# Layer normalisation's reciprocal root as logarithm, exponential and a Newton step, and the ReLU on ScalarE, in a fused attention kernel

## The chip, the core and the metric

The kernel runs on one core of a Trainium2 chip. Its engines work side by side, each through its own list in order: TensorE (PE, with its weight loads shown apart as PEld), VectorE (DVE), ScalarE (ACT), GpSimd (POOL), and SyncE (SP), whose queue only starts transfers here. They wait for each other by semaphores. The metric is device time in microseconds (us), the median of several runs.

## The reference

For each of 16384 samples (50 rows of 64 numbers, f32) an attention of two heads is computed whose query weights depend on the sample's domain (8 of them), then a residual, a ReLU and a layer normalisation with the domain's scale and bias:

```
keys, values = x @ W_key, x @ W_Value;  querys = x @ W_Query[idx]
attn = softmax(q @ k.T / sqrt(32));     out = attn @ v + x @ W_Res
out  = relu(out)
mean = mean(out, -1);  var = mean((out - mean)**2, -1)
out  = (out - mean) * rsqrt(var + 1e-6) * gamma[idx] + beta[idx]
```

## The kernel before, in words

The samples are sorted by domain and worked on in chunks of ten. The engines run a software pipeline: a **round** is one pass of the variable `t` and has five **steps**, `u` = 0 to 4, one chunk entering in each. There are 330 rounds with new chunks (`t` = 5 to 334); the normalisation of finished samples trails behind (`t` = 12 to 341, in steps 0 to 4 of the same rounds), so that in the last rounds, after `t` = 334, only the trailing work is left. Everything is ordered by hand: each engine's function `body` lists, step by step, what that engine does, and it does it in that order. An instruction whose input is late holds all that stands behind it on its engine.

**TensorE**, in each step: the query product into `ps_t` (L706, needs the chunk's weights `a_sb`), attention times values into `ps_y` (L717), in steps 3 and 4 transposes of new input into `ps_xt` (L729), in steps 2 to 4 transposes of finished rows into `ps_bk` (L739), the scores `ps_s` (L748), the transposed softmax `ps_pt` (L758), the values `ps_v` (L765), and the residual, which opens the next `ps_y` (L772).

**VectorE**: sum and reciprocal of the exponentials (L535, L538), the ReLU from `ps_y` to `yt` (L545), row maximum `mx` and subtraction into `e_sb` (L558, L563), and of the normalisation: the centred rows `c_sb` (`centre`, L503 and L507, steps 2 to 4), the sums of squares (L515) and `lvar` (L569) in step 1, and `scaled` (L524), which multiplies the centred rows by `rstd` in two halves: half 0 in step 3, half 1 in step 0 of the next round.

**ScalarE**: `t_sb` from `ps_t` (L614), the squares (L603, step 0), `xint` (L623, step 1), `xt` from `ps_xt` (L635, steps 3 and 4), `pt_sb` from `ps_pt` (L642), the exponential (L646), and `vbd` from `ps_v` (L650).

**GpSimd**: the softmax's normalisation (L350) in every step, the row fetches `xin` (L321, step 3), the writes `out_y` (L362, step 1), the fetch of scale and bias `gb_sb` (L378, step 2), and in step 2, behind that, `rstd` by the power -0.5 in two instructions (L386). `affine` (L333, L337) applies scale and bias, half 0 in step 4 and half 1 in step 0.

**SyncE** starts, per step, the weights `a_sb` of a chunk (L259) and its two inputs `xbd` (L269). In step 0 it first waits, ahead of `xbd`, until both halves of the last round's `xt` are written (the semaphore of L635), and behind `xbd` it starts `yst` (L276), 625 KB of finished rows. So in its list `xt` of step 4 stands ahead of `xbd` of the next step 0, then `yst`, then `a_sb` of step 1. It runs ahead of TensorE as far as buffers allow.

Of the kernel before, what the change touches and what calls it, by code (L numbers as in the profile page):

```python
# [23 lines left out]
ALU = mybir.AluOpType  # L24
# [8 lines left out]
P = 128  # L33
# [52 lines left out]
def build(nc, x, ids, w_q, w_k, w_v, w_res, ln_scale, ln_bias, out):  # L86
# [12 lines left out]
    with ExitStack() as ctx:  # L99
# [56 lines left out]
        def scratch(n, parts=P):  # L156
# [41 lines left out]
            t_mm s_mm rt_mm v_mm pt_mm av_mm xt_mm bk_mm  # L198
            t_ev v_ev e_exp pt_ev xt_ev sq_done
            xc_done max_done sub_done sum_done rc_done y_ev  # L200
            lsum_done c_done lsq_done lvar_done n_done e_norm rstd_done x_idx_done o_idx_done g_idx_done pool_go
            gam_done o_done""".split()
        S = {n: sem(n) for n in names}
        a_in = [sem(f"a_in{b}") for b in range(U)]
# [77 lines left out]
        def _(pool):  # L282
            n = [0]

            def link(ins):
# [20 lines left out]
            link(nc.gpsimd.memset(mhalf[:, :], -0.5))  # L306
# [32 lines left out]
            def body(t, on):  # L339
                if "x0" in on:  # L340
                    x_list(0)
                    gather_x(0)
                for u in range(U):
                    if lagged(on, u, 2):

                        c, b = chunk(t, u, 2), (u - 2) % U
                        pool.wait_ge(S["rc_done"], c + 1)
                        v = e_sb[0:TOK, b, :].rearrange("p (g j) -> p g j", j=F)
                        r = sm[0:TOK, b, :].rearrange("p (g a) -> p g a", a=1).to_broadcast([TOK, 2 * PC, F])
                        nc.gpsimd.tensor_tensor(v, v, r, ALU.mult).then_inc(S["e_norm"], 1)  # L350
# [15 lines left out]
                    if u == 1 and "ln" in on:  # L366
                        k = t - 12
                        pool.wait_ge(S["g_tab_in"], PC * 16)
                        ge(pool, S["g_in"], k * 16)
                        nc.gpsimd.tensor_copy(g_idx[:, :], g_tab[:, bass.ds(k // ITS, 1)]  # L370
                                              ).then_inc(S["g_idx_done"], 1)
                    if u == 2 and "ln" in on:

                        k = t - 12
                        pool.wait_ge(S["g_idx_done"], k + 1)
                        ge(pool, S["o_done"], k * GQ)
                        pool.sem_inc(S["pool_go"], 1)
                        pool.indirect_dma_start(  # L378
                            gb_sb[:, :, :].rearrange("p a e -> p (a e)"), None, gb_tab,
                            bass.IndirectOffsetOnAxis(g_idx[:, 0:1], 0),  # L380
                            bounds_check=D - 1, oob_is_err=False).then_inc(S["g_in"], 16)
                        pool.wait_ge(S["lvar_done"], k + 1)
                        ge(pool, S["n_done"], k * 2)
                        for s in range(2):
                            r = slice(s * FI, (s + 1) * FI)
                            nc.gpsimd.tensor_tensor(rstd[0:NP, r], lvar[0:NP, r],  # L386
                                                    mhalf[0:NP, :].to_broadcast([NP, FI]), ALU.pow
                                                    ).then_inc(S["rstd_done"], 1)
                    if u == 2 and "x" in on:
# [13 lines left out]
        def _(dve):  # L403
# [113 lines left out]

            def scaled(k, s):

                dve.wait_ge(S["rstd_done"], (k + 1) * 2)  # L520
                ge(dve, S["o_done"], (k - 1) * GQ + s + 1)
                r = rstd[0:NP, :].rearrange("p (f s) -> p f s", s=2)[:, :, s:s + 1].to_broadcast([NP, FI, E])
                c = c_sb[0:NP, bass.ds(k % 2, 1), :, s, :].rearrange("p a f e -> p (a f) e")
                nc.vector.tensor_tensor(n_sb[0:NP, s, :, :], c, r, ALU.mult).then_inc(S["n_done"], 1)  # L524

            def body(t, on):
                k = t - 12
                for u in range(U):
                    sv = ps_s[0:TOK, 0:W].rearrange("p (g j) -> p g j", j=F)
                    if lagged(on, u, 2):  # L530
# [8 lines left out]
                    if lagged(on, u, 4):  # L539

                        c = chunk(t, u, 4)
                        dve.wait_ge(S["av_mm"], c + 1)
                        if u == 4 and "y_full" in on:
                            dve.wait_ge(S["y_in"], (t - 10) // ITS * (ITS * 16))
                        nc.vector.tensor_scalar(yt[:, :, pairs(c)], ps_y[:, 0:HW_].rearrange("p (q f) -> p f q", q=PC),  # L545
                                                0.0, None, ALU.max).then_inc(S["y_ev"], 1)
                    if u == 0 and "out" in on:
                        scaled(t - 13, 1)
                    if u == 1 and "ln" in on:
                        squares(k, 0)  # L550
                    if u == 3 and "ln" in on:
                        scaled(k, 0)
                    if lagged(on, u, 1):

# [10 lines left out]
                    if u == 1 and "ln" in on:  # L565
                        squares(k, 1)
                        dve.wait_ge(S["lsq_done"], (k + 1) * 2)
                        ge(dve, S["rstd_done"], k * 2)
                        nc.vector.tensor_scalar(lvar[0:NP, :], lsq[0:NP, :], float(E * E), EPS * E * E,  # L569
                                                ALU.mult, ALU.add).then_inc(S["lvar_done"], 1)  # L570
                    if u >= 2 and "bk" in on:
                        centre(t - 11, u - 2)

            over(dve, {"front": FRONT, "seventh": (6, 7), "lag": LAG,
                       "y_full": (15, NI + 5), "bk": BK, "ln": LN, "first ln": (12, 13), "out": OUT}, body)

        @block.scalar
        def _(act):

            act.wait_ge(S["wt_ps"], 1)  # L580
            nc.scalar.activation(wqt.rearrange("p d o -> p (d o)"), ps_t[0:E, 0:D * E], ACT.Copy
                                 ).then_inc(S["act_c"], 1)
# [25 lines left out]
            def body(t, on):  # L608
                for u in range(U):
                    if "front" in on:  # L610
                        c, b = chunk(t, u), BUF3[u]
                        act.wait_ge(S["t_mm"], c + 1)
                        ge(act, S["s_mm"], c - AGO3[u] + 1)
                        nc.scalar.activation(t_sb[:, b, :, :, :],  # L614
                                             ps_t[:, 0:W].rearrange("p (h q i) -> p q h i", h=H, q=PC),
                                             ACT.Copy).then_inc(S["t_ev"], 1)
                    if "ln" in on and u == 0:
                        square(t - 12, 0)
                        square(t - 12, 1)
# [18 lines left out]
                    if lagged(on, u, 3):  # L638
                        c, b = chunk(t, u, 3), BUF3[(u - 3) % U]
                        act.wait_ge(S["pt_mm"], c + 1)  # L640
                        ge(act, S["av_mm"], c - AGO3[(u - 3) % U] + 1)
                        nc.scalar.activation(pt_sb[0:TOK, b, :], ps_pt[0:TOK, 0:W], ACT.Copy).then_inc(S["pt_ev"], 1)  # L642
                    if lagged(on, u, 1):
                        c, b = chunk(t, u, 1), (u - 1) % U
                        act.wait_ge(S["sub_done"], c + 1)
# [154 lines left out]
```

## Time and profile before

| | |
|---|---|
| median of 3 runs | 8633.13 us (8631.03 to 8640.19) |
| the profiled execution, its own time | 8651.08 us |
| its span, first to last instruction | 8649.3 us |
| busy: PE / PEld | 8207.7 us (95%) / 7232.0 us (84%) |
| busy: DVE / ACT / POOL | 6844.8 (79%) / 5432.7 (63%) / 6995.5 us (81%) |
| mean granted TensorE clock | 0.986 |

An engine's busy time is the sum of its instructions' spans. Matmuls overlap, and their ends are modelled, so that starts are the better measure on TensorE. In the rows, "x" with a number counts merged instructions, and a bracket at the end of a line is the engine's idle time just before it and what ended that ("issue" where nothing that the profile shows was waited for). The profiled execution took 18 us more than the median.

### The profile page before, as it was taken

Reading aid. Unit: us, or ns where it says so; the run is one execution under the profiler, and the core shown is the slowest. Engines: PE = TensorE matmul, PEld = TensorE weight load, DVE = VectorE, ACT = ScalarE, POOL = GpSimd, SP = SyncE. Lnnn points to the kernel's source line nnn. Section 1 sums busy time; section 2 is a strip of 40 time slices with the busy share of each in tenths; the row PEclk is TensorE's granted clock in tenths of the full one; section 3 lists DMA queues with packets and bytes.
Section 4 is the critical chain, followed back from the end, with each engine's and each line's share of the span. In section 5 each row is a group of like instructions: output and inputs, shape, how many; then the busy total and the mean of one; then the engine's idle time right before and its main releaser. Section 6 shows DMA issues by size and latency. Waiting matters only on the chain.

```text
span 8649.3 us, 285142 instructions
## 1 busy us (share of the span) xinstructions
PE 8207.7 (95%) x91083; PEld 7232.0 (84%) x91083; DVE 6844.8 (79%) x12202; ACT 5432.7 (63%) x9935; POOL 6995.5 (81%) x6288
## 2 busy tenths in 40 slices
PE   6999999999999999999999999999999999999994
PEld 5888888888888888888888888888888888888883
DVE  6688888888878888788888887878888888888885
ACT  2666666666666666666666666666666666666662
POOL 1588888888888888888888888888888888888886
PEclk8999999999999999999999999999999999999996
DMA  2444444444444444444444444444444444444442
GB/s 47 109 130 129 130 129 128 130 129 130 132 126 132 126 132 129 129 129 129 129 129 130 129 132 127 132 126 133 127 131 129 130 129 129 129 128 130 128 120 67
DMA packets 1899855, 1080.88 MB, mean 125 GB/s; under 512 B 1600560, under 2 KB 1811896, under 8 KB 1899827
## 3 DMA queue, kind: packets, MB, share of 16 engines
q1 hardware_dynamic: 1783667, 639.34, 28.9%
q0 software_dynamic: 116160, 441.18, 17.7%
q8 instruction: 16, 0.26, 0.0%
q14 instruction: 12, 0.10, 0.0%
HBM read 238.21 MB, written 216.28 MB: 53 GB/s over the span
## 4 chain that ended last, share of the span: by engine, by line
POOL 36%; issue 27%; DVE 21%; PE 10%; DVEq 3%; POOLq 2%; DMA 1%; ACT 0%; SPq 0%; ACTq 0%
POOL rstd L386 14%; POOL n_sb L333 6%; DVE n_sb L524 5%; DVE mx L558 5%; POOL o_sb L337 5%; POOL out_y L362 5%; DVE lsum L503 5%; POOL gb_sb L378 4%; PE ps_s L748 4%; PE ps_bk L739 3%; DVE sm L535 2%; DVE c_sb L507 2%; DVEq L524 1%; POOL g_idx L370 1%; DVEq L83 1%
## 5 line engine op out<-in xcount | busy, mean ns | idle before, releaser
L350 POOL TENSOR_TENSOR e_sb<-e_sb,sm 100x500 f32<-100x500 f32 x1650 | 1683.8, 1020 | 756.0 <-DVE sm L538 755.9
L646 ACT ACTIVATE e_sb<-e_sb 100x500 f32<-100x500 f32 x1650 | 1023.2, 620 | 1456.7 <-DVE e_sb L563 1456.6
L706 PE MATMUL ps_t<-xt,a_sb 128*128 (+1 forms) x6600 | 1694.3, 379 | 191.2 <-DMA a_sb<-a_tab 190.3
L748 PE MATMUL ps_s<-xbd,t_sb 128*100 128x100 f32 x16500 | 1783.7, 256 | 0.0
L765 PE MATMUL ps_v<-wv,xbd 128*100 128x64 f32 x16500 | 1682.7, 249 | 0.0
L642 ACT ACTIVATE pt_sb<-ps_pt 100x500 f32<-100x500 f32 x1650 | 969.0, 587 | 1095.1 <-PE ps_pt L758 808.3
L748 PEld LDWEIGHTS ps_s<-xbd,t_sb 128*100 128x100 f32 x16500 | 1610.3, 168 | 37.6
L706 PEld LDWEIGHTS ps_t<-xt,a_sb 128*128 128x128 f32 x6600 | 1229.4, 190 | 436.9 <-issue 304.9
L765 PEld LDWEIGHTS ps_v<-wv,xbd 128*100 128x100 f32 x16500 | 1591.2, 168 | 0.0
L717 PEld LDWEIGHTS ps_y<-pt_sb,vbd 100*64 100x64 f32 x33000 | 1096.6, 137 | 531.4 <-issue 530.7
L650 ACT ACTIVATE vbd<-ps_v,vmask 100x320 f32<-100x320 f32 x3300 | 1532.5, 515 | 2.0 <-PE ps_v L765 2.0
L558 DVE TENSOR_REDUCE mx<-ps_s 100x10 f32<-100x500 f32 x1650 | 1108.5, 672 | 440.4 <-PE ps_s L748 439.5
L524 DVE TENSOR_TENSOR n_sb<-c_sb,rstd 125x640 f32<-125x640 f32 x660 | 909.4, 1378 | 507.0 <-POOL rstd L386 503.1
L717 PE MATMUL ps_y<-pt_sb,vbd 100*64 100x50 f32 x33000 | 1305.4, 226 | 0.0
L386 POOL TENSOR_TENSOR rstd<-lvar,mhalf 125x10 f32<-125x10 f32 x660 | 1294.3, 1974 | 10.0
L535 DVE TENSOR_REDUCE sm<-e_sb 100x10 f32<-100x500 f32 x1650 | 1101.5, 668 | 244.0 <-ACT e_sb L646 244.0
L333 POOL TENSOR_TENSOR n_sb<-n_sb,gb_sb 125x640 f32<-125x640 f32 x660 | 1014.2, 1537 | 266.9 <-DVE n_sb L524 266.9
L563 DVE TENSOR_TENSOR e_sb<-ps_s,mx 100x500 f32<-100x500 f32 x1650 | 1119.4, 678 | 56.5
L337 POOL TENSOR_TENSOR o_sb<-n_sb,gb_sb 125x640 f32<-125x640 f32 x660 | 1019.7, 1545 | 74.7
L772 PE MATMUL ps_y<-xt,wres 128*128 (+1 forms) x3300 | 1059.1, 403 | 2.1 <-DVE yt L545 2.1
L758 PE MATMUL ps_pt<-ident,e_sb 100*100 100x100 f32 x8250 | 984.8, 249 | 0.0
L614 ACT ACTIVATE t_sb<-ps_t 128x500 f32<-128x500 f32 x1650 | 967.3, 586 | 13.5 <-PE ps_t L706 13.4
(99 smaller groups left out, 9738.8 us busy)
## 6 DMA issues: line engine op xcount, KB each, us to landing
a_sb<-a_tab SPq DMA_DIRECT2D x1650, 128.0 KB, 2.1
xbd<-xt SPq DMA_DIRECT2D x3300, 62.5 KB, 2.2
yst<-yt SPq DMA_DIRECT2D x330, 625.0 KB, 4.0
xin<-in_x,x_idx POOLq DMA_INDIRECT x660, 4.1
out_y<-o_sb,o_idx POOLq DMA_INDIRECT x660
gb_sb<-gb_scratch,g_idx POOLq DMA_INDIRECT x330, 3.7
xt<-in_w_q SPq DMA_DIRECT2D x1, 128.0 KB, 3.0
g_tab<-gdom_scratch SPq DMA_DIRECT2D x5, 6.4 KB
```

The lines of the kernel that those rows point to most:

```text
L333: nc.gpsimd.tensor_tensor(nv, nv, gam, ALU.mult).then_inc(S["gam_done"], 1)
L337: nc.gpsimd.tensor_tensor(ov, nv, bet, ALU.add).then_inc(S["o_done"], 1)
L350: nc.gpsimd.tensor_tensor(v, v, r, ALU.mult).then_inc(S["e_norm"], 1)
L386: nc.gpsimd.tensor_tensor(rstd[0:NP, r], lvar[0:NP, r], mhalf[0:NP, :].to_broadcast([NP, FI]), ALU.pow).then_inc(S["rstd_done"], 1)
L524: nc.vector.tensor_tensor(n_sb[0:NP, s, :, :], c, r, ALU.mult).then_inc(S["n_done"], 1)
L535: nc.vector.tensor_reduce(out=sm[0:TOK, b, :], in_=e_sb[0:TOK, b, :].rearrange("p (g j) -> p g j", j=F), axis=AX_X, op=ALU.add).then_inc(S ...
L558: nc.vector.tensor_reduce(out=mx[0:TOK, b, :], in_=sv, axis=AX_X, op=ALU.max).then_inc(S["max_done"], 1)
L650: last = nc.scalar.activation(vbd[0:TOK, b, :, :, s, :], ps_v[0:TOK, 0:PC * E].rearrange("p (q h d) -> p q h d", q=PC, h=H), ACT.Copy, sca ...
L706: last = nc.tensor.matmul(ps_t[:, h * HW_:(h + 1) * HW_], a_sb[:, u, h, :, :].rearrange("p s e -> p (s e)"), xt[:, pairs(c), :].rearrange( ...
L717: last = nc.tensor.matmul(ps_y[h * E:(h + 1) * E, q * F:(q + 1) * F], vbd[0:TOK, b, q, h, :, :].rearrange("p s d -> p (s d)"), pt_sb[0:TOK ...
L748: last = nc.tensor.matmul(ps_s[0:TOK, q * TOK:(q + 1) * TOK], t_sb[:, BUF3[b], q, :, :].rearrange("p h i -> p (h i)"), xbd[:, b, q, :, :]. ...
L765: last = nc.tensor.matmul(ps_v[0:TOK, q * E:(q + 1) * E], xbd[:, b, q, :, :].rearrange("p s j -> p (s j)"), wv[:, :], start=True, stop=True)
```

## The change

Three things change. First, `rstd` is no longer a power on GpSimd. VectorE writes, right behind `lvar`, a second small tensor `lhalf` (minus half of the same sum); ScalarE takes in step 2 a logarithm of `lvar` and the exponential of minus half of that (`rs0`); GpSimd makes in step 3, behind the softmax's normalisation and ahead of the row fetches, one Newton step from it in four small instructions, each waiting for the one before. Second, `scaled` of half 0 goes from VectorE's step 3 to its step 4. Third, the ReLU goes from VectorE to ScalarE, in every step right behind `t_sb`. A table set that holds logarithm and exponential is chosen at the start.

```diff
 # GpSimd, step 2 -> step 3
-                        pool.wait_ge(S["lvar_done"], k + 1)
-                        for s in range(2):
-                            nc.gpsimd.tensor_tensor(rstd[0:NP, r], lvar[0:NP, r],
-                                                    mhalf[0:NP, :].to_broadcast([NP, FI]), ALU.pow
+                    if u == 3 and "ln" in on:
+                        pool.wait_ge(S["lhalf_done"], k + 1)
+                        pool.wait_ge(S["rs0_done"], k + 1)
+                        nc.gpsimd.tensor_tensor(a, v, y, ALU.mult).then_inc(S["nw_done"], 1)
+                        pool.wait_ge(S["nw_done"], k * 3 + 1)
+                        nc.gpsimd.tensor_tensor(b, a, y, ALU.mult).then_inc(S["nw_done"], 1)
+                        pool.wait_ge(S["nw_done"], k * 3 + 2)
+                        nc.gpsimd.tensor_tensor(c, b, three2[0:NP, :].to_broadcast([NP, 2 * FI]), ALU.add).then_inc(S["nw_done"], 1)
+                        pool.wait_ge(S["nw_done"], k * 3 + 3)
+                        nc.gpsimd.tensor_tensor(r, y, c, ALU.mult).then_inc(S["rstd_done"], 1)
 # VectorE
-                        nc.vector.tensor_scalar(yt[:, :, pairs(c)], ps_y[:, 0:HW_].rearrange("p (q f) -> p f q", q=PC),
-                                                0.0, None, ALU.max).then_inc(S["y_ev"], 1)
-                    if u == 3 and "ln" in on:
+                    if u == 4 and "ln" in on:
                         scaled(k, 0)
+                        nc.vector.tensor_scalar(lhalf[0:NP, :], lsq[0:NP, :], -0.5 * E * E, -0.5 * EPS * E * E,
+                                                ALU.mult, ALU.add).then_inc(S["lhalf_done"], 1)
 # ScalarE
+            nc.scalar.preload_act_table_set("natural_log_exp_and_others")
+                    if lagged(on, u, 4):
+                        act.wait_ge(S["av_mm"], c + 1)
+                        nc.scalar.activation(yt[:, :, pairs(c)], ps_y[:, 0:HW_].rearrange("p (q f) -> p f q", q=PC),
+                                             ACT.Relu).then_inc(S["y_ev"], 1)
+                    if "ln" in on and u == 2:
+                        act.wait_ge(S["lvar_done"], k + 1)
+                        nc.scalar.activation(lln[0:NP, :], lvar[0:NP, :], ACT.Ln).then_inc(S["ln_done"], 1)
+                        act.wait_ge(S["ln_done"], k + 1)
+                        nc.scalar.activation(rs0[0:NP, :], lln[0:NP, :], ACT.Exp, scale=-0.5
+                                             ).then_inc(S["rs0_done"], 1)
```

VectorE's list in the body of the main loop, from the sum of step 3 to the subtraction of step 4, before (line numbers of the kernel before):

```order
L535 TENSOR_REDUCE sm<-e_sb 100x10
L538 RECIPROCAL sm<-sm 100x10
L545 ISA
L545 TENSOR_SCALAR yt<-ps_y 128x50x5
L83 ISA
L524 ISA
L524 TENSOR_TENSOR n_sb<-c_sb,rstd 125x640
L556 REGISTER_ALU
L558 TENSOR_REDUCE mx<-ps_s 100x10
L563 TENSOR_TENSOR e_sb<-ps_s,mx 100x500
```

and now, from the same sum on (line numbers of the changed kernel; L549 and L552 are the sum and the reciprocal, L564 and L569 maximum and subtraction, L517 and L521 `centre`, L538 `scaled`):

```order
L549 TENSOR_REDUCE sm<-e_sb 100x10
L552 RECIPROCAL sm<-sm 100x10
L562 REGISTER_ALU
L83 REGISTER_ALU
L564 TENSOR_REDUCE mx<-ps_s 100x10
L569 TENSOR_TENSOR e_sb<-ps_s,mx 100x500
L513 REGISTER_ALU
L517 TENSOR_REDUCE lsum<-ps_bk 125x6
L521 ISA
L521 SCALAR_TENSOR_TENSOR c_sb<-ps_bk,lsum 125x384
L549 TENSOR_REDUCE sm<-e_sb 100x10
L552 RECIPROCAL sm<-sm 100x10
```

Between the reciprocal of step 3 and its maximum, the ReLU and `scaled` are gone; `scaled` (with its wait for `rstd`) now stands behind the last row shown, in step 4.

ScalarE's list in the same loop, step 4, before:

```order
L614 ACTIVATE t_sb<-ps_t 128x500
L627 REGISTER_ALU
L635 ISA
L635 ACTIVATE xt<-ps_xt 128x125x5
L642 ACTIVATE pt_sb<-ps_pt 100x500
```

and now (L622 `t_sb`, L631 the ReLU, L651 `xt`, L658 `pt_sb`):

```order
L622 ACTIVATE t_sb<-ps_t 128x500
L631 ISA
L631 ACTIVATE yt<-ps_y 128x50x5
L643 REGISTER_ALU
L651 ISA
L651 ACTIVATE xt<-ps_xt 128x125x5
L658 ACTIVATE pt_sb<-ps_pt 100x500
```

The ReLU, which waits for L717 of the same step, stands ahead of `xt`, for which SyncE waits.

## Rows read from the trace of the kernel before

**Rows 1.** Stretch table: us, busy (count) per engine, granted clock, DMA share, GB/s.
```profile
3000.00:4000.00 1000.00, 970.27 (x10860) 856.85 (x10861) 806.11 (x1422) 649.18 (x1185) 835.32 (x751) 1.00 0.48 130
```
**Rows 2.** Waits, whole run: who waited for whom, us in total, times, longest.
```profile
DVE n_sb L524 <- POOL rstd L386: 503.1, 330, 9.6
```
**Rows 3.** Timeline, one round: start us, us, engine, line, op, tiles, count, idle before.
```profile
5006.63 1.11 PE L706 MATMUL ps_t<-xt,a_sb 128*128 x4 [0.54 <-DMA a_sb<-a_tab]
...
5022.72 0.76 PE L729 MATMUL ps_xt<-ident,xint 125*128 125x125 f32 x5
...
5024.15 0.78 ACT L635 ACTIVATE xt<-ps_xt 128x625 f32 x1
...
5027.09 0.63 SPq L276 DMA_DIRECT2D yst<-yt  x1
...
5028.62 0.52 SPq L259 DMA_DIRECT2D a_sb<-a_tab  x1
...
5031.91 1.11 PE L706 MATMUL ps_t<-xt,a_sb 128*128 x4 [0.65 <-DMA a_sb<-a_tab]
```
**Rows 4.** The same timeline, VectorE, ScalarE and GpSimd in steps 3 and 4.
```profile
5015.27 3.92 POOL L386 TENSOR_TENSOR rstd<-lvar,mhalf 125x10 f32<-125x10 f32 x2
...
5017.50 0.22 DVE L538 RECIPROCAL sm<-sm 100x10 f32<-100x10 f32 x1
...
5018.42 1.04 PE L748 MATMUL ps_s<-xbd,t_sb 128*100 128x100 f32 x10
...
5019.49 1.51 DVE L524 TENSOR_TENSOR n_sb<-c_sb,rstd 125x640 f32<-125x640 f32 x1 [1.29 <-POOL rstd L386]
...
5020.92 0.67 DVE L558 TENSOR_REDUCE mx<-ps_s 100x10 f32<-100x500 f32 x1
...
5021.99 0.79 PE L717 MATMUL ps_y<-pt_sb,vbd 100*64 100x50 f32 x20
...
5022.31 1.00 POOL L321 DMA_INDIRECT xin<-in_x,x_idx  x1 [0.30 <-issue]
5022.33 0.62 ACT L646 ACTIVATE e_sb<-e_sb 100x500 f32<-100x500 f32 x1 [1.82 <-DVE e_sb L563]
...
5023.68 0.58 ACT L614 ACTIVATE t_sb<-ps_t 128x500 f32<-128x500 f32 x1
```
**Rows 5.** Timeline of a round before any normalisation runs.
```profile
311.29 0.76 PE L729 MATMUL ps_xt<-ident,xint 125*128 125x125 f32 x5
312.24 0.76 ACT L635 ACTIVATE xt<-ps_xt 128x625 f32 x1 [0.80 <-PE ps_xt L729]
```
**Rows 6.** Groups by line and shape: busy us, mean ns | idle before, releaser.
```profile
L350 POOL TENSOR_TENSOR e_sb<-e_sb,sm 100x500 f32<-100x500 f32 x1650 | 1683.8, 1020 | 756.0 <-DVE sm L538 755.9
...
L614 ACT ACTIVATE t_sb<-ps_t 128x500 f32<-128x500 f32 x1650 | 967.3, 586 | 13.5 <-PE ps_t L706 13.4
...
L314 POOL COPY x_idx<-idx_tab 128x2 int32 x324 | 56.6, 175 | 19.4 <-ACT xint L623 19.4
...
L589 ACT ACTIVATE a_tab<-ps_xt 64x64 f32<-64x64 f32 x16 | 2.6, 212 | 0.7 <-PE ps_xt L691 0.6
```
**Rows 7.** One line's instructions (first row: 3000 to 6000 us): ns min/median/max, first, last start.
```profile
L386 POOL TENSOR_TENSOR rstd<-lvar,mhalf x236: 1947/1976/2006, 3014.7 to 5981.8; 125x10 f32<-125x10 f32 x118
```
**Rows 8.** Transfers of one line, us to landing (min/median/max): the row fetches L321.
```profile
DMA to landing us min/median/max: 3.6/4.1/6.2
```
**Rows 9.** Timeline around 5233 to 5240 us, one round later than the others.
```profile
5233.73 1.11 PE L706 MATMUL ps_t<-xt,a_sb 128*128 x4 [0.57 <-DMA a_sb<-a_tab]
...
5239.55 1.04 POOL L362 DMA_INDIRECT out_y<-o_sb,o_idx  x1 [2.69 <-issue]
```
**Rows 10.** Timeline of the last rounds, where TensorE gets no new chunks.
```profile
8604.32 3.92 POOL L386 TENSOR_TENSOR rstd<-lvar,mhalf 125x10 f32<-125x10 f32 x2
...
8608.54 0.83 DVE L524 TENSOR_TENSOR n_sb<-c_sb,rstd 125x640 f32<-125x640 f32 x1 [8.56 <-POOL rstd L386]
...
8623.00 3.93 POOL L386 TENSOR_TENSOR rstd<-lvar,mhalf 125x10 f32<-125x10 f32 x2
```

More of the change, by code:

```diff
@@ L119, in build @@
         vmask = sb("vmask", [P, 2])
-        mhalf = sb("mhalf", [P, 1])
+        three2 = sb("three2", [P, 1])
         idx_tab = sb("idx_tab", [P, NI * 2], I32)
@@ L145, in build @@
         lvar = sb("lvar", [P, 2 * FI])
+        lhalf = sb("lhalf", [P, 2 * FI])
+        lln = sb("lln", [P, 2 * FI])
+        rs0 = sb("rs0", [P, 2 * FI])
+        nw1 = sb("nw1", [P, 2 * FI])
+        nw2 = sb("nw2", [P, 2 * FI])
+        nw3 = sb("nw3", [P, 2 * FI])
         rstd = sb("rstd", [P, 2 * FI])
@@ L200, in build @@
             xc_done max_done sub_done sum_done rc_done y_ev
-            lsum_done c_done lsq_done lvar_done n_done e_norm rstd_done x_idx_done o_idx_done g_idx_done pool_go
+            lsum_done c_done lsq_done lvar_done lhalf_done ln_done rs0_done nw_done n_done e_norm rstd_done x_idx_done o_idx_done g_idx_done pool_go
             gam_done o_done""".split()
@@ L305, in _ @@
                                 allow_small_or_imprecise_dtypes=True))
-            link(nc.gpsimd.memset(mhalf[:, :], -0.5))
+            link(nc.gpsimd.memset(three2[:, :], 1.5))
             link(nc.gpsimd.memset(xin[:, :, :, :], 0.0))
@@ L381, in body @@
                             bounds_check=D - 1, oob_is_err=False).then_inc(S["g_in"], 16)
-                        pool.wait_ge(S["lvar_done"], k + 1)
-                        ge(pool, S["n_done"], k * 2)
-                        for s in range(2):
-                            r = slice(s * FI, (s + 1) * FI)
-                            nc.gpsimd.tensor_tensor(rstd[0:NP, r], lvar[0:NP, r],
-                                                    mhalf[0:NP, :].to_broadcast([NP, FI]), ALU.pow
-                                                    ).then_inc(S["rstd_done"], 1)
                     if u == 2 and "x" in on:
@@ L392, in body @@
                         x_list(t + 1)
+                    if u == 3 and "ln" in on:
+                        k = t - 12
+                        v, y, r = lhalf[0:NP, :], rs0[0:NP, :], rstd[0:NP, :]
+                        a, b, c = nw1[0:NP, :], nw2[0:NP, :], nw3[0:NP, :]
+                        pool.wait_ge(S["lhalf_done"], k + 1)
[6 more added lines that the diff above has]
+                        pool.wait_ge(S["nw_done"], k * 3 + 3)
+                        ge(pool, S["n_done"], k * 2)
+                        nc.gpsimd.tensor_tensor(r, y, c, ALU.mult).then_inc(S["rstd_done"], 1)
                     if u == 3 and "x" in on:
@@ L518, in scaled @@
             def scaled(k, s):
-                dve.wait_ge(S["rstd_done"], (k + 1) * 2)
+                dve.wait_ge(S["rstd_done"], k + 1)
                 ge(dve, S["o_done"], (k - 1) * GQ + s + 1)
@@ L538, in body @@
                         nc.vector.reciprocal(sm[0:TOK, b, :], sm[0:TOK, b, :]).then_inc(S["rc_done"], 1)
[L539 to L544, printed above, removed]
-                        nc.vector.tensor_scalar(yt[:, :, pairs(c)], ps_y[:, 0:HW_].rearrange("p (q f) -> p f q", q=PC),
-                                                0.0, None, ALU.max).then_inc(S["y_ev"], 1)
                     if u == 0 and "out" in on:
@@ L567, in body @@
                         dve.wait_ge(S["lsq_done"], (k + 1) * 2)
-                        ge(dve, S["rstd_done"], k * 2)
+                        ge(dve, S["rstd_done"], k)
                         nc.vector.tensor_scalar(lvar[0:NP, :], lsq[0:NP, :], float(E * E), EPS * E * E,
                                                 ALU.mult, ALU.add).then_inc(S["lvar_done"], 1)
+                        nc.vector.tensor_scalar(lhalf[0:NP, :], lsq[0:NP, :], -0.5 * E * E, -0.5 * EPS * E * E,
+                                                ALU.mult, ALU.add).then_inc(S["lhalf_done"], 1)
                     if u >= 2 and "bk" in on:
                         centre(t - 11, u - 2)
-            over(dve, {"front": FRONT, "seventh": (6, 7), "lag": LAG,
-                       "y_full": (15, NI + 5), "bk": BK, "ln": LN, "first ln": (12, 13), "out": OUT}, body)
+            over(dve, {"front": FRONT, "seventh": (6, 7), "lag": LAG, "bk": BK, "ln": LN, "first ln": (12, 13), "out": OUT}, body)
         @block.scalar
         def _(act):
+            nc.scalar.preload_act_table_set("natural_log_exp_and_others")
             act.wait_ge(S["wt_ps"], 1)
@@ L616, in body @@
                                              ACT.Copy).then_inc(S["t_ev"], 1)
+                    if lagged(on, u, 4):
+                        c = chunk(t, u, 4)
+                        act.wait_ge(S["av_mm"], c + 1)
+                        if u == 4 and "y_full" in on:
+                            act.wait_ge(S["y_in"], (t - 10) // ITS * (ITS * 16))
+                        nc.scalar.activation(yt[:, :, pairs(c)], ps_y[:, 0:HW_].rearrange("p (q f) -> p f q", q=PC),
+                                             ACT.Relu).then_inc(S["y_ev"], 1)
                     if "ln" in on and u == 0:
@@ L642, in body @@
                         nc.scalar.activation(pt_sb[0:TOK, b, :], ps_pt[0:TOK, 0:W], ACT.Copy).then_inc(S["pt_ev"], 1)
+                    if "ln" in on and u == 2:
+                        k = t - 12
+                        act.wait_ge(S["lvar_done"], k + 1)
+                        ge(act, S["rs0_done"], k)
+                        nc.scalar.activation(lln[0:NP, :], lvar[0:NP, :], ACT.Ln).then_inc(S["ln_done"], 1)
+                        act.wait_ge(S["ln_done"], k + 1)
+                        ge(act, S["rstd_done"], k)
+                        nc.scalar.activation(rs0[0:NP, :], lln[0:NP, :], ACT.Exp, scale=-0.5
+                                             ).then_inc(S["rs0_done"], 1)
                     if lagged(on, u, 1):
@@ L656, in _ @@
             over(act, {"first": (0, 1), "xt": XT, "front": FRONT, "seventh": (6, 7),
-                       "lag": LAG, "ln": LN, "first ln": (12, 13)}, body)
+                       "lag": LAG, "y_full": (15, NI + 5), "ln": LN, "first ln": (12, 13)}, body)
         @block.tensor
```

## The prediction

> **What bounds the kernel now.** I read the stretch table first. Between 3000 and 4000 us TensorE is busy for 970 of 1000 us, ScalarE for 649, GpSimd for 835, VectorE for 806, and the granted clock is 1.00, the 2.4 GHz level [rows 1]. So there is room on every engine but TensorE, and the question is what TensorE still waits for. The waits name VectorE's `scaled` behind `rstd`: 503 us in 330 rounds, 1.5 us each [rows 2].
>
> The timeline of one round says how that gets to TensorE [rows 3]. L706 of step 1 starts at 5006.63 and, one round later, at 5031.91: a round is **25.28 us**. Both times it starts late, since its weights `a_sb` land late (the bracket: 0.54 and 0.65 us of waiting for that transfer). I follow the loop in three parts:
> - L706 at 5006.63 to the transposes L729 of step 4 at 5022.72: 16.09 us, all TensorE's own work.
> - L729 to ScalarE's `xt` (L635) at 5024.15: 1.43 us.
> - `xt` to L706 of the next step 1 at 5031.91: 7.76 us. SyncE waits for `xt`, then starts `xbd`, `yst` (5027.09) and `a_sb` (5028.62), which lands 3.3 us later, behind `yst`.
>
> The middle part is the slack one. Before any normalisation runs, the same `xt` starts 312.24 − 311.29 = 0.95 us after L729 with ScalarE idle [rows 5]: that is the transposes' own 0.76 and 0.2 to start. In the steady round it comes 0.48 later because ScalarE's queue is late, and the reason stands in [rows 4]: GpSimd's two powers run from 5015.27 to 5019.19, `scaled` waits for them and ends at 5021.0, while the scores for the maximum had been ready at 5018.42 + 1.04 = 5019.46. The maximum starts at 5020.92, 1.46 late, the exponential at 5022.33 after 1.82 of idling, `t_sb` at 5023.68, and `xt` behind it.
>
> **The change part by part.** *The power goes, `scaled` moves.* VectorE's step 3 then holds nothing that waits for `rstd`. The maximum of step 3 starts when the scores are there, 5019.50 instead of 5020.92, so subtraction, exponential, `vbd` and `t_sb` come 1.42 earlier, `t_sb` at about 5022.26. `xt` then waits for the transposes alone: 5022.72 + 0.95 = 5023.67. The round becomes 16.09 + 0.95 + 7.76 = **24.80**, that is 0.48 less. More isn't to be had: of the 1.42 us, 0.94 ends as idling on ScalarE, since the transposes are late next.
>
> *The ReLU on ScalarE.* It stands between `t_sb` and `xt`. Its input L717 ends at 5021.99 + 0.79 = 5022.78 [rows 4]; with the 0.2 to start it runs from about 5022.98. Its length lies between a copy of 64 columns (212 ns) and one of 500 (586 ns) [rows 6]; by a line between these, 250 columns take 0.37. I take 0.40, since source and target are strided. It ends at 5023.38, before `xt` can start at 5023.67: nothing on the path. Even 0.586 ends at 5023.57. Its cover, the wait for the transposes, would be gone from 0.7 us on, and each further 0.1 us would cost 33 us in all. In the other steps ScalarE gains 0.4 us of work; with 649 of 1000 us busy, 16.4 per round, it gets 5 × 0.4 + 2 × 0.2 (logarithm and exponential, 20 columns each, at the row of 64) = 2.4 more: 18.8 of 24.8. The Trainium skill speaks against this move: "ScalarE: Activation LUTs", Rules for kernel authors, puts relu on VectorE. Its price, 186 ns + 0.833 ns for each of 250 columns, an estimate of 0.39, would leave the sum as it is; no run here shows a ReLU on ScalarE.
>
> *Logarithm and exponential.* They delay step 2's exponential by 0.4 to 0.5. VectorE's sum of step 3 comes behind it, and the maximum of step 3 waits for scores until 5019.46, while the reciprocal ends at 5017.72 [rows 4]: 1.7 us of cover.
>
> *The Newton step.* Four instructions of 20 columns on GpSimd; the nearest rows are a copy of 2 columns (175 ns) and the softmax's product of 500 (1020 ns) [rows 6]. I take 0.2 each, near the small one, plus 0.1 for each wait: 1.2 us. GpSimd reaches step 3's softmax when the reciprocal is done, 5017.8 (now 5019.3), ends it at 5018.8, and has `rstd` by 5020.0. The row fetches then start a little earlier than now, the second at 5021.6 instead of 5022.31. VectorE comes to `scaled` in step 4 at about 5023.0, 3 us after `rstd`. `scaled` takes 0.83 alone and 1.51 beside GpSimd's product [rows 4, 10]; at 1.5 it ends at 5024.6, when the scores of step 4 are ready too: no loss. `lhalf`, one instruction of 20 columns on VectorE, lies in front of step 2, whose maximum waits for TensorE; I cost it at nothing, and at 0.3 us at most of that cover.
>
> *How many rounds.* The normalisation overlaps new chunks for `t` = 12 to 334, 323 rounds: 323 × 0.48 = **155 us**.
>
> *Late rounds.* Nine ordinary rounds take (5233.73 − 5006.63) / 9 = 25.23 each [rows 3, 9]. Over 118 pairs of powers, from 3014.7 to 5981.8 less the 1.98 of the last pair's first, the mean is 25.34 [rows 7]. The difference comes from rounds such as that of 5239.55, where the write `out_y` starts only after 2.69 us of idling [rows 9], and all behind it on GpSimd, `rstd` with it, is late by 2 us or more. That is 0.11 × 323 = 36 us. With 3 us between `rstd` and `scaled` it would no longer reach VectorE, but it still delays the row fetches; I count half, **18 us**, and 0 to 36 for the range.
>
> *The last rounds.* Without chunks a round is GpSimd's own list, 8623.00 − 8604.32 = 18.7 us [rows 10], with both powers (3.92) in it. They shrink to 1.2, a gain of 2.7. `centre` of step 3 no longer stands behind `scaled`, which is worth up to 1.5 more. Seven rounds at 3.5: **25 us**.
>
> The sum against the profiled execution's own time: 8651 − 155 − 18 − 25 = 8453. It took 18 us more than the median of the runs, which I take off again: **8435 us**, 2.3% less than 8633.
>
> **The rivals.** *GpSimd's row fetches meet `yst` (slower).* The second fetch lands 4.1 us after its start [rows 8], now at 5026.4, ahead of `yst` at 5027.09 [rows 3, 4]. After the change I put it at 5025.7 against 5026.6 for `yst`, a gap of 0.9. If each Newton instruction cost as much as the product of 500 columns (1.02), the fetches would start 3.3 us later than I put them and run beside `yst` and `a_sb` for 2.4 us; at an equal share of the transfer engines `a_sb` lands 1.2 to 2.4 later. The round is then 26.0 to 27.2, the time 8633 + 323 × (0.72 to 1.92) − 25 = 8840 to 9230. It decides from about 0.55 us per Newton instruction, where 0.5 to 1 us of overlap eats the 0.48. For it: small instructions on GpSimd have one row only, and ten columns of the power took 1.98. Against: that is the power's price, not a product's.
>
> *ScalarE's list gets late elsewhere (half of the gain).* The squares of step 0 and `xint` of step 1 each get a ReLU that waits for L717 ahead of them. I see about 1 us of cover, as TensorE needs `pt_sb` only in the next step. If that is short by 0.25 us per round, the gain is 0.23 × 323 = 74, plus 25: 8534. Between 8500 and 8610.
>
> *The transfers set the round anyway (no change).* If `a_sb` lands when other traffic allows it and not 7.76 us after `xt`, the 0.48 turns into a longer landing; only the last rounds gain: some 8610, at the edge of what can be told from no change.
>
> *The change doesn't do what it says:* if `rstd` came later than 5023, VectorE would wait in step 4 instead. It needs 3 us of error in the Newton step, and then the first rival holds already.
>
> **How the numbers follow.** Forecast (8385 to 8500) 70%; half of the gain 14%; no change 5%; slower 11%, the fetches most of it. What a measurement of this kernel can tell from no change is about 0.2%, 17 us. Range: below, all 36 of the late rounds and a landing 0.1 us quicker (32 us) give 8385; above, it takes in most of the half gain, to 8560. Faster 0.84, same 0.05, slower 0.11.
>
> **What would show it.** Right: L635 of step 4 starts 0.95 after L729; the maximum of step 3 carries a wait for the scores instead of `rstd`; the round is 24.8 and L706 of step 1 still waits for `a_sb`, by some 0.5 us less. Wrong: a ReLU above 0.7 us in front of `xt`; Newton instructions above 0.5 us; a second fetch that lands behind the start of `yst`; more than 7.8 us from `xt` to L706; new idle time in front of L717.

## The result, and the profile after

The changed kernel takes **8423.03 us** (median of 4 runs, 8416.7 to 8424.91) against 8636.66 of the kernel before in the same session (4 runs, 8631.03 to 8643.56): a ratio of **0.9751 [0.9734, 0.9768]**. The forecast was 8435, its range 8385 to 8560. The profiled execution of the changed kernel took 8423.83 us, 0.8 more than the median.

Line numbers move in the changed kernel: the query product L706 is L731, the transposes L729 are L754, `xt` L635 is L651, `t_sb` L622, the ReLU L631, `scaled` L538, the maximum L564, the Newton step L399 to L406, the row fetches L327, SyncE's `xbd` L275, `yst` L282, `a_sb` L265.

The chain of work that ended last, followed back from the last instruction and summed by engine (a q at the end marks an engine's queue), from the profile page, first of the kernel before, then of the changed one:

```profile
POOL 36%; issue 27%; DVE 21%; PE 10%; DVEq 3%; POOLq 2%; DMA 1%; ACT 0%; SPq 0%; ACTq 0%
...
PE 68%; DMA 12%; SPq 11%; issue 4%; ACT 3%; DVE 1%; POOL 1%; ACTq 0%; POOLq 0%; DVEq 0%
```

In the changed kernel GpSimd has 1% of it. What TensorE still meets is transfers and SyncE's queue (SPq), which is the loop that the prediction followed. In the kernel before, GpSimd and VectorE hold the chain, and transfers have 1%: the page names another loop than the prediction's, and the later experiments come back to it. The stretch table, in the same stretch and columns as [rows 1]:

```profile
3000.00:4000.00 1000.00, 983.26 (x11131) 876.39 (x11130) 742.18 (x1294) 753.23 (x1496) 741.13 (x851) 1.00 0.49 133
```

ScalarE has 104 us more of 1000 than before, VectorE 64 and GpSimd 94 less, TensorE 13 more. The waits that answer to [rows 2], and TensorE's for `a_sb` and for the centred rows `c_sb`, which are made from `ps_bk` and let TensorE fill that again (us in total, times, longest), before:

```profile
PEld ps_bk L739 <- DVE c_sb L507: 193.7, 333, 9.9
...
PE ps_t L706 <- DMA a_sb<-a_tab: 190.3, 312, 2.2
```

and after:

```profile
DVE n_sb L538 <- POOL rstd L406: 39.7, 7, 8.3
...
PE ps_t L731 <- DMA a_sb<-a_tab: 138.1, 321, 2.2
...
PEld ps_bk L764 <- DVE c_sb L521: 60.7, 15, 7.8
```

503 us of waiting for `rstd` in 330 rounds have become 39.7 in 7, all in the last rounds. TensorE's wait for `a_sb` is left, 0.43 us in each of 321 rounds, where it had been 0.61. Its wait for `c_sb`, 133 us less, is gone from all rounds but the last. The timeline of one round, as [rows 3, 4]:

```profile
5002.73 0.22 POOL L399 TENSOR_TENSOR nw<-lhalf,rs 125x20 f32<-125x20 f32 x1
5003.32 0.68 DVE L564 TENSOR_REDUCE mx<-ps_s 100x10 f32<-100x500 f32 x1 [1.67 <-PE ps_s L773]
5003.63 0.23 POOL L406 TENSOR_TENSOR rstd<-rs,nw 125x20 f32<-125x20 f32 x1
...
5005.94 1.01 POOL L327 DMA_INDIRECT xin<-in_x,x_idx  x1 [0.30 <-issue]
5006.10 0.59 ACT L622 ACTIVATE t_sb<-ps_t 128x500 f32<-128x500 f32 x1
...
5006.45 0.75 PE L754 MATMUL ps_xt<-ident,xint 125*128 125x125 f32 x5
...
5006.78 0.82 DVE L538 TENSOR_TENSOR n_sb<-c_sb,rstd 125x640 f32<-125x640 f32 x1
5006.84 0.42 ACT L631 ACTIVATE yt<-ps_y 128x250 f32 x1 [0.15 <-issue]
5006.97 1.52 POOL L356 TENSOR_TENSOR e_sb<-e_sb,sm 100x500 f32<-100x500 f32 x1
...
5007.40 0.76 ACT L651 ACTIVATE xt<-ps_xt 128x625 f32 x1
...
5010.33 0.63 SPq L282 DMA_DIRECT2D yst<-yt  x1
...
5011.85 0.52 SPq L265 DMA_DIRECT2D a_sb<-a_tab  x1
...
5015.14 1.11 PE L731 MATMUL ps_t<-xt,a_sb 128*128 x4 [0.47 <-DMA a_sb<-a_tab]
```

The maximum of step 3 waits for its scores, no longer for `rstd`. `xt` starts at 5007.40, **0.95** after the transposes (1.43 in [rows 3, 4]), and L731 of step 1 7.74 after `xt` (7.76 before). The length of a round comes from the first and last start of one line between 3000 and 6000 us (columns as in [rows 7]):

```profile
L406 POOL TENSOR_TENSOR rstd<-rs,nw x122: 228/230/233, 3001.3 to 5992.4; 125x20 f32<-125x20 f32 x122
```

(5992.4 − 3001.3) / 121 = **24.72 us**, against 25.34 before.

### The profile page after: what moved, and what is told of

It is laid out like the page before. It is cut to its first block, busy times and chain, and to the rows that moved or that the text cites. A ratio compares the mean times of both kernels' runs of the same rounds, so it can differ in the third digit from the quotient of the medians.

```text
span 8421.7 us, 288439 instructions
## 1 busy us (share of the span) xinstructions
PE 8107.8 (96%) x91083; PEld 7204.0 (86%) x91083; DVE 6155.1 (73%) x10882; ACT 6153.4 (73%) x12245; POOL 6049.8 (72%) x6948
## 4 chain that ended last, share of the span: by engine, by line
PE 68%; DMA 12%; SPq 11%; issue 4%; ACT 3%; DVE 1%; POOL 1%; ACTq 0%; POOLq 0%; DVEq 0%
PE ps_t L731 15%; PE ps_s L773 12%; PE ps_y L742 11%; DMA a_sb<-a_tab 11%; PE ps_v L790 10%; PE ps_y L797 6%; PE ps_xt L754 5%; PE ps_pt L783 5%; SPq L275 5%; PE ps_bk L764 3%; SPq L282 3%; ACT xt L651 3%; SPq L264 2%; PE ps_y L695 0%; ACTq L651 0%
## 5 line engine op out<-in xcount | busy, mean ns | idle before, releaser
L356 POOL TENSOR_TENSOR e_sb<-e_sb,sm 100x500 f32<-100x500 f32 x1650 | 1850.2, 1121 | 1251.7 <-DVE sm L552 1243.4
L564 DVE TENSOR_REDUCE mx<-ps_s 100x10 f32<-100x500 f32 x1650 | 1115.2, 676 | 1538.4 <-PE ps_s L773 1426.0
L731 PE MATMUL ps_t<-xt,a_sb 128*128 (+1 forms) x6600 | 1695.2, 379 | 139.0 <-DMA a_sb<-a_tab 138.1
L658 ACT ACTIVATE pt_sb<-ps_pt 100x500 f32<-100x500 f32 x1650 | 968.5, 587 | 818.7 <-PE ps_pt L783 735.1
L731 PEld LDWEIGHTS ps_t<-xt,a_sb 128*128 128x128 f32 x6600 | 1228.7, 190 | 387.6 <-issue 256.0
L549 DVE TENSOR_REDUCE sm<-e_sb 100x10 f32<-100x500 f32 x1650 | 1101.1, 667 | 244.0 <-ACT e_sb L671 244.0
L569 DVE TENSOR_TENSOR e_sb<-ps_s,mx 100x500 f32<-100x500 f32 x1650 | 1119.0, 678 | 56.8
L622 ACT ACTIVATE t_sb<-ps_t 128x500 f32<-128x500 f32 x1650 | 967.4, 586 | 8.0 <-PE ps_t L731 7.9
L327 POOL DMA_INDIRECT xin<-in_x,x_idx x660 | 688.3, 1043 | 327.4 <-issue 322.1
L538 DVE TENSOR_TENSOR n_sb<-c_sb,rstd 125x640 f32<-125x640 f32 x660 | 791.4, 1199 | 122.2 <-issue 64.2
```

Of the source, the lines that this page charges most:

```text
L549: nc.vector.tensor_reduce(out=sm[0:TOK, b, :], in_=e_sb[0:TOK, b, :].rearrange("p (g j) -> p g j", j=F), axis=AX_X, op=ALU.add).then_inc(S ...
L564: nc.vector.tensor_reduce(out=mx[0:TOK, b, :], in_=sv, axis=AX_X, op=ALU.max).then_inc(S["max_done"], 1)
L569: nc.vector.tensor_tensor(e_sb[0:TOK, b, :].rearrange("p (g j) -> p g j", j=F), sv, m, ALU.subtract).then_inc(S["sub_done"], 1)
L731: last = nc.tensor.matmul(ps_t[:, h * HW_:(h + 1) * HW_], a_sb[:, u, h, :, :].rearrange("p s e -> p (s e)"), xt[:, pairs(c), :].rearrange( ...
```

## Experiments

Each ratio is to the kernel before, run on the same chip in the same job.

**One line of the change alone.** The kernel before, with `scaled` of half 0 moved and nothing else; power and ReLU stay:

```diff
-                    if u == 3 and "ln" in on:
+                    if u == 4 and "ln" in on:
                         scaled(k, 0)
```

> The kernel before with one edit: scaled of half 0 goes from VectorE's step 3 to its step 4; the power and the ReLU stay where they were. My theory (what costs is that VectorE waits for rstd ahead of the maximum of step 3; the power itself is hidden once nothing waits for it): the power is done 4 us before step 4, so xt of step 4 starts 0.95 us after L729, the round falls from 25.23 to 24.7-24.8, and the time to 8430-8480. Rival (GpSimd's 3.9 us of power are what has to go): the round stays above 25.1, the time at 8600-8640.

Measured: 8448.53 us, 0.978 [0.9763, 0.9796]. Its timeline (lines of the kernel before):

```profile
5010.90 0.75 PE L729 MATMUL ps_xt<-ident,xint 125*128 125x125 f32 x5
...
5011.85 0.77 ACT L635 ACTIVATE xt<-ps_xt 128x625 f32 x1 [0.81 <-PE ps_xt L729]
...
5019.58 1.10 PE L706 MATMUL ps_t<-xt,a_sb 128*128 x4 [0.47 <-DMA a_sb<-a_tab]
```

Again 0.95 and 7.73, with the power still in. The moved line alone takes off 184.6 of the 213.6 us (8633.08 − 8448.53, against the whole change's 8636.66 − 8423.03). In the stretch of [rows 7] the round is 24.76. The last rounds take about 17.6 us each here (18.7 before, [rows 10]), 15.8 in the changed kernel.

**The cheaper root without the move.** The changed kernel with `scaled` back in step 3 and the ReLU back on VectorE:

```diff
+                        nc.vector.tensor_scalar(yt[:, :, pairs(c)], ..., 0.0, None, ALU.max).then_inc(S["y_ev"], 1)
-                    if u == 4 and "ln" in on:
+                    if u == 3 and "ln" in on:
                         scaled(k, 0)
-                        nc.scalar.activation(yt[:, :, pairs(c)], ..., ACT.Relu).then_inc(S["y_ev"], 1)
```

> The changed kernel with the other two parts undone: logarithm, exponential and Newton step stay, scaled of half 0 is back in step 3 and the ReLU back on VectorE. My theory: rstd comes 2.2 us after the reciprocal of step 3, about 0.7 us later than the power gave it, and scaled, 0.8 instead of 1.5 us long, ends when it did; the round stays at 25.2-25.4, only the last rounds gain: 8600-8650. Rival (the cheaper root is the gain): a round of 24.7-24.9 and 8430-8490.

Measured: 8638.32 us, 1.0001 [0.9991, 1.001], no gain. GpSimd's softmax and VectorE in step 3:

```profile
5021.99 1.02 POOL L356 TENSOR_TENSOR e_sb<-e_sb,sm 100x500 f32<-100x500 f32 x1 [2.29 <-DVE sm L552]
...
5024.50 0.83 DVE L538 TENSOR_TENSOR n_sb<-c_sb,rstd 125x640 f32<-125x640 f32 x1 [2.12 <-POOL rstd L406]
...
5025.24 0.67 DVE L572 TENSOR_REDUCE mx<-ps_s 100x10 f32<-100x500 f32 x1
```

The Newton step is short, but it stands behind the softmax of its step, and so `scaled` and the maximum behind it still wait for `rstd`. In this place 1.1 us of GpSimd's time in place of 3.9 bring nothing. The place is part of that result: GpSimd idles for 2.29 us ahead of that softmax, and `rs0` had been ready since 5019.91, so by these starts a Newton step ahead of the softmax would have been done before VectorE came to `scaled`. No run tried that order.

**The ReLU back on VectorE**, the rest of the change kept (the two ReLU lines of the diff above):

> The changed kernel with the ReLU back on VectorE. My theory: the ReLU was hidden on either engine; in step 4 it makes scaled and the maximum 0.4 us later, which no one waits for: a round of 24.7-24.75 and 8415-8440, the same as the changed kernel. Rival (the ReLU's move carries a share): 8480-8600.

Measured: 8422.06 us, 0.9751 [0.9735, 0.9768], the same as with the ReLU on ScalarE. The Trainium skill ("ScalarE: Activation LUTs", Rules for kernel authors) puts relu on VectorE; in this kernel neither engine sets the round and it makes no difference. Its 0.412 us on ScalarE agree with the estimate of 0.39 worked out from that page.

This run and the first experiment have the same order and the ReLU on VectorE, and differ by the root alone: 26 us (8448.53 − 8422.06). Half of that is the round, 24.76 against 24.72, (5994.7 − 3003.5) / 121, and half the last rounds. So the cheaper root is worth little here, but not nothing.

**Is it ScalarE's order ahead of `xt`?** Extra ReLUs into a scratch tile, right ahead of each true one, one more and then two more per step:

```diff
+                        nc.scalar.activation(junk[:, u, :, :], ps_y[:, 0:HW_].rearrange("p (q f) -> p f q", q=PC),
+                                             ACT.Relu)
                         nc.scalar.activation(yt[:, :, pairs(c)], ..., ACT.Relu).then_inc(S["y_ev"], 1)
```

> The changed kernel with every ReLU on ScalarE done twice, the first into a tile that no one reads. My theory (0.7 us of cover ahead of xt in step 4): the second ReLU ends about 0.3 us behind the transposes' release, xt of step 4 starts 1.2-1.3 us after L754 instead of 0.95, the round grows by the same, to 25.0, the time to 8490-8550. Rival A (ScalarE has room, no effect): 8415-8435. Rival B (ScalarE's list as a whole gets late, in step 0 or 1 as well): above 8600.

> The changed kernel with three ReLUs on ScalarE in each step (two of them into a scratch tile), one more than the run with two. In that run the second ReLU started 0.28 us after the first, and ended at 5025.14, where xt started at once, 0.94 us after its transposes: the cover was used up to the last hundredth. If that reading holds, a third ReLU starts 0.28 us later again and nothing hides it: the round grows from 24.69 to 24.97, and the time by 323 x 0.28 = 90 us to about 8500 (8470 to 8520), with xt 1.2 us after L754's successor line. The rival, that ScalarE's order in front of xt does not set the loop at all, gives 8400 to 8425.

Measured: 8409.9 us with two, 0.9738 [0.9722, 0.9754]; 8449.62 with three, 0.978 [0.9764, 0.9796]. Both missed the numbers written down. Step 4 with two:

```profile
5024.20 0.75 PE L757 MATMUL ps_xt<-ident,xint 125*128 125x125 f32 x5
...
5024.45 0.38 ACT L632 ACTIVATE junk<-ps_y 128x250 f32<-128x250 f32 x1
...
5024.73 0.41 ACT L634 ACTIVATE yt<-ps_y 128x250 f32 x1
...
5025.14 0.77 ACT L654 ACTIVATE xt<-ps_xt 128x625 f32 x1
```

and with three:

```profile
5024.19 0.75 PE L759 MATMUL ps_xt<-ident,xint 125*128 125x125 f32 x5
...
5024.44 0.38 ACT L632 ACTIVATE junk<-ps_y 128x250 f32<-128x250 f32 x1
...
5024.72 0.37 ACT L634 ACTIVATE junk<-ps_y 128x250 f32<-128x250 f32 x1
...
5024.98 0.42 ACT L636 ACTIVATE yt<-ps_y 128x250 f32 x1
5025.25 0.77 ACT L656 ACTIVATE xt<-ps_xt 128x625 f32 x1
```

A ReLU of 0.37 to 0.42 us holds the next instruction for 0.26 to 0.28 only. With two, `xt` still starts 0.94 after the transposes: it could have started 0.28 after the last ReLU, at 5025.01, so 0.13 of cover is left. The third ReLU takes 0.27; `xt` now starts 1.06 after the transposes, 0.12 late, and 0.12 × 323 = 39 us, where 8449.62 − 8409.9 = 39.7 were measured (36 by the ratios, since the two ran in different jobs); the mean round goes from 24.69 to 24.82. So the loop runs through `xt` on ScalarE, and from the point where the cover ends each 0.1 us costs what the prediction said (33 us in all). That two ReLUs are 13 us *faster* than one isn't explained: the intervals of the two ratios overlap, but the round too is shorter, 24.69 against 24.72, and nothing in the rows says why.

**`yst` one step later.** If the loop is xt, `yst`, `a_sb`, it opens when SyncE starts `yst` behind `a_sb` of step 1:

```diff
 # SyncE
-                    if u == 0 and "bk" in on:
+                    if u == 1 and "bk" in on:
```

> The changed kernel with one edit on SyncE: the start of yst goes from step 0 to step 1, behind the weights and inputs of step 1. My theory (the loop from xt over yst to a_sb sets the round): a_sb of step 1 is started 1.5 us earlier and lands in 2.1 instead of 3.3 us, before TensorE wants it; its 0.8 us of waiting per round go, the round falls to 23.9-24.0 and the time to 8160-8230. Rival (TensorE's own work sets the round already, or the later yst holds up the transposes of step 2): 8380-8440.

Measured: **8202.36 us, 0.9499 [0.9483, 0.9515]**, faster than both kernels. The same stretch of 1000 us as above:

```profile
3000.00:4000.00 1000.00, 1000.00 (x11444) 904.63 (x11443) 760.44 (x1331) 764.68 (x1539) 760.22 (x873) 1.00 0.50 137
```

TensorE is never idle in it, of its waits for `a_sb` 2.2 us are left in the whole run, and a round is 24.04 us: (5976.8 − 3019.9) / 123 by `rstd`. TensorE's own work is now the bound, and has 97% of the chain on the profile page.

**The rival: fetches that meet `yst`.** The changed kernel with the row fetches moved from GpSimd's step 3 to step 4, so that they start about where the first rival had put them:

```diff
-                    if u == 3 and "x" in on:
+                    if u == 4 and "x" in on:
```

> The changed kernel with one edit on GpSimd: the two row fetches go from step 3 to step 4, behind the softmax's product and ahead of the scale. The second fetch then starts some 4 us later, at about the time of yst, and runs beside yst and a_sb. Rival of the prediction (equal shares of the transfer engines): a_sb of step 1 lands 1.7-3.5 us later, the round is 26.4-28, the time 8950-9500. The other view (the engines, busy for half of the time, have room): a_sb lands at most 0.3 later, a round of 24.7-25.0, the time 8420-8520.

Measured: **10245.1 us, 1.1865 [1.1845, 1.1885]**, beyond both numbers. One step of the timeline:

```profile
5001.03 1.01 POOL L327 DMA_INDIRECT xin<-in_x,x_idx  x1 [0.30 <-issue]
...
5001.33 0.63 SPq L282 DMA_DIRECT2D yst<-yt  x1
...
5002.85 0.87 SPq L265 DMA_DIRECT2D a_sb<-a_tab  x1
...
5008.87 1.96 PE L731 MATMUL ps_t<-xt,a_sb 128*128 x4 [3.20 <-DMA a_sb<-a_tab]
...
5016.51 1.01 PE L731 MATMUL ps_t<-xt,a_sb 128*128 x4
```

and two stretches of it (columns as in [rows 1]):

```profile
5000.00:5008.00 8.00, 5.67 (x63) 4.82 (x61) 6.83 (x12) 6.16 (x12) 7.52 (x6) 1.00 0.83 203
5009.00:5017.00 8.00, 8.00 (x54) 7.03 (x55) 2.81 (x6) 4.10 (x7) 4.14 (x6) 0.58 0.57 161
```

The rival's mechanism is real: with the fetches beside `yst`, L731 starts 6.0 us after `a_sb` is issued, not 3.3. That is 3.20 of idling on TensorE in place of 0.47. But it has a second price, which the steady rounds of neither kernel showed: behind that idling the granted clock is 0.58 on average for 8 us, near the lower level (0.5, 1.2 GHz), and the query product takes 1.96 where it had taken 1.01 to 1.11. From L731 of step 1 to that of step 2 pass 7.64 us, where the changed kernel takes 4.48 (5015.14 to 5019.62). So 2.73 of longer waiting and 3.16 behind it at the lower clock, 5.9 in this round; the mean round went from 24.72 to 30.46, 5.74 more.

**What limits the kernel before once `yst` is out of the way.** The same line of SyncE in the kernel before, alone, and with `scaled` moved:

> The kernel before with the start of yst in step 1 and nothing else. My theory (0.48 us of the change's gain was the wait for a_sb, so that it goes without the change too): xt stays late, but a_sb lands in time in spite of it; what is left of VectorE's wait for rstd is the 0.3 us of TensorE waiting for c_sb in step 4: a round of 24.3-24.5 and 8290-8370. Rival (rstd sets the round by itself, through GpSimd's list): above 25 and 8550.

> The kernel before with two edits in the order alone: scaled of half 0 in step 4, and the start of yst in step 1. The power stays on GpSimd, the ReLU on VectorE. My theory (the power hides): a round of 24.0-24.1 and 8210-8240, 10 to 30 us above the changed kernel with the later yst, mostly from the last rounds. Rival (GpSimd, 21.2 of 24 us busy, becomes the bound): a round above 24.3, 8300 or more.

Measured: 8563.57 us alone, 0.9917 [0.99, 0.9933]; 8318.18 with the move, 0.9633 [0.9617, 0.9649]. Both times are those of the rivals. Alone, the waits for `a_sb` are gone, but the mean round is still 25.10, (5995.2 − 1.98 − 3006.8) / 119 by the power's starts. Its waits, and its chain:

```profile
DVE n_sb L524 <- POOL rstd L386: 687.3, 330, 9.6
...
PEld ps_bk L739 <- DVE c_sb L507: 377.8, 333, 9.9
...
POOL 37%; issue 27%; DVE 21%; PE 10%; DVEq 3%; POOLq 2%; DMA 0%; ACT 0%; SPq 0%; ACTq 0%
```

The kernel before thus held two loops of almost one length: the one through `xt`, `yst` and `a_sb`, with which its mean round is 25.34, and one of 25.10 in which `rstd` holds `scaled`, that holds the centred rows `c_sb`, and TensorE waits for these. The second has the same chain as the kernel before, to within a point. With `scaled` moved it is gone too, and the round is 24.37, (5998.8 − 3001.2) / 123 by the power's first and last start. Here the rival's number came, but not its reason: GpSimd is busy for 856 of the 1000 us from 3000 on, and has 1% of the chain:

```profile
PE 54%; DVE 20%; issue 20%; DVEq 3%; POOL 1%; DMA 1%; ACT 0%; SPq 0%; POOLq 0%; ACTq 0%
```

VectorE has come into it. In the timeline `scaled` takes 2.38 us beside two of GpSimd's instructions, which fits, but how the 0.33 us between 24.37 and 24.04 are made up was not taken apart:

```profile
5006.35 1.00 POOL L321 DMA_INDIRECT xin<-in_x,x_idx  x1 [0.30 <-issue]
5006.72 2.38 DVE L524 TENSOR_TENSOR n_sb<-c_sb,rstd 125x640 f32<-125x640 f32 x1
5007.38 1.03 POOL L350 TENSOR_TENSOR e_sb<-e_sb,sm 100x500 f32<-100x500 f32 x1
```

**Which part of the change is worth the 116 us between 8318 and 8202?** The fastest kernel with the ReLU on VectorE:

> The changed kernel with yst started one step later, as in the fastest run so far (8202), but with the ReLU back on VectorE, where the kernel before has it. It parts the 116 us between that run and the one with the power and the ReLU kept (8318): if they are all the cheaper root on GpSimd, this run takes 8202 too (8195 to 8215); if VectorE's load of the ReLU in front of what GpSimd waits for sets the round once the wait for a_sb is gone, it takes 8260 to 8318.

Measured: 8203.4 us, 0.9496 [0.948, 0.9512], the same as with the ReLU on ScalarE. So all 116 us are the cheaper root's. It pays most where the wait for `a_sb` is gone: with that wait in place it was worth 26.

## Why the prediction was right, step by step

- **The loop's middle part.** 1.43 was to become 0.95, and it did, to the hundredth; the other two parts stayed (16.08 from L731 at 4990.37 to the transposes at 5006.45, against 16.09; 7.74 against 7.76). The single round was to be 24.80 and is 24.77 (from one `rstd` at 5003.63 to the next at 5028.40). What the prediction didn't separate: of the three edits that it costs together, the moved line alone does it (first experiment), and the root that gives the change its name does nothing in the old order (second).
- **A second loop, not priced.** The prediction follows one loop, through `xt`, `yst` and `a_sb`. The kernel before held another of 25.10, through `rstd`, `scaled` and `c_sb`, and the page's chain lies on that one. Had it stayed, a round of 24.80 was out of reach. The moved line opens it as well, since it is the same wait for `rstd` that feeds both, so that the number came out; that the opened loop would be shorter than 24.80 (24.37 with the power kept) was luck as far as the prediction goes.
- **One sign was wrong.** TensorE's wait for `a_sb` was to shrink by some 0.5 us and shrank by 0.18, 52 us in all. The larger part, 133 us, came off its wait for `c_sb`, which the prediction doesn't mention. Together they are 185 of the 200 us by which the rounds got shorter.
- **The unit costs.** The ReLU 412 ns (0.40 forecast), the Newton instructions 219 to 230 (200), logarithm and exponential 211 and 219 (200), the Newton step from first start to last end 1.13 us (1.2):

```profile
L631 ACT ACTIVATE yt<-ps_y 128x250 f32 x1635 | 673.3, 412 | 106.2 <-issue 49.5 <-PE ps_y L742 1.0
...
L666 ACT ACTIVATE rs<-lln 125x20 f32<-125x20 f32 x330 | 72.3, 219 | 10.4
```

- **The ReLU's cover.** It was there, and of the size forecast: with three, the first ReLU starts at 5024.44, and 0.95 behind the transposes is 5025.14, 0.7 later. Too high was the price of a ReLU against it, its whole span. In a row each holds the engine for 0.27 only, so the cover ended with the third, not with the second.
- **Late rounds, mis-sized.** The term was put at half of 36 us. In the changed kernel the mean round is no longer than an ordinary one. Between 3000 and 6000 us the fetch of scale and bias (L384) still starts about 2.1 us late in five rounds (26.83 to 26.86), but the next round is as much shorter (22.51 to 22.62), and the other 110 take 24.67 to 24.77. So all of the 0.11 per round is gone: 36.
- **The last rounds, mis-sized.** The start of the Newton step comes every 15.8 us, (8398.24 − 8303.38) / 6, not every 15.2: 7 × 2.9 = 20 us instead of 25.

```profile
8303.38 0.25 POOL L399 TENSOR_TENSOR nw<-lhalf,rs 125x20 f32<-125x20 f32 x1
...
8398.24 0.25 POOL L399 TENSOR_TENSOR nw<-lhalf,rs 125x20 f32<-125x20 f32 x1
```

- **The sum.** 323 × (25.34 − 24.72) = 200 and 20 make 220 of the 227 us between the two profiled executions (8651.08 − 8423.83); the prediction had 198. By the medians it is 214. The 18 us were rightly taken off, as the profiled execution of the kernel before lay that much above its median, and that of the changed kernel 0.8.
- **The row fetches.** The second starts 0.5 us ahead of the transposes of step 4, not 1.1: ahead of the first stand 0.69 us of issue, where the kernel before has 0.18. It still landed ahead of `yst`: with the median landing of 3.9 us at 5009.8, `yst` starts at 5010.33.
- **The slower rival** had the right mechanism and too low a price, since it had no term for the clock. Its 8840 to 9230 became 10245 when it was made to happen, with fetches about 4 us later. What held it off was the Newton instructions' length, 0.22 against the 0.55 from which it was to decide; where between these it sets in, no run shows.
- **Half the gain, or none.** ScalarE's list got late in no step that counts: the ReLU off ScalarE changes nothing (third experiment), and a second one on it costs nothing (fourth). `a_sb` came as many us behind `xt` as before.

## What to carry to other kernels

Before costing a cheaper instruction, find out whether its length or its place in another engine's queue is what holds that queue: here one moved line is worth 185 us, and the cheaper root nothing in the old order, 26 in the new one, and 116 once the next wait is gone too. Look for a second loop before pricing the first: the page's chain named it here. Follow the loop round to the instruction that starts it; the transfer that stands in front of the one waited for (`yst` ahead of `a_sb`) was worth 221 us behind the change, about as much as the change itself (214), and 72 without it. And price a longer wait of TensorE with the clock that follows it, not with the wait alone.

## What the hardware showed that had not been expected

- A wait of 3.20 us in each round put TensorE on half clock for most of the next step (0.58 over 8 us; 0.889 over the whole run, against 0.989), while waits of 0.43 a round on average left it at 1.00 (3000 to 4000 us of the changed kernel).
- ScalarE starts the ReLUs of 250 columns 0.26 to 0.28 us apart where each lasts 0.37 to 0.42: behind another, one costs about two thirds of its span.
- VectorE's `scaled` and GpSimd's product hold each other off, and the later one pays: 1.51 for `scaled` ([rows 4]) and 1.02 for the product where the product began 0.19 earlier (the line below), 0.82 and 1.52 in the changed kernel, where `scaled` began 0.19 earlier. The Trainium skill ("SBUF — State Buffer", SBUF: two separate sides) has the two engines share one pair of ports under a lock that lasts for a whole instruction, where VectorE's has two inputs in SBUF and GpSimd's reads SBUF; both traces agree.

```profile
5019.30 1.02 POOL L350 TENSOR_TENSOR e_sb<-e_sb,sm 100x500 f32<-100x500 f32 x1
```
